# Two stacked graph-attention layers on 8 cores: edge factors, sign sums and row gathers ordered anew around the first tile

## The chip, the cores and the metric

The kernel runs on the 8 cores of one Trainium2 chip. Each core computes 256 of the 2048 output rows, with no exchange between cores. The metric is the device time in microseconds of the slowest core. The engines are TensorE (PE), VectorE (DVE), ScalarE (ACT), GpSimd (POOL) and SyncE (SP), which only issues DMAs.

## What is computed

Two graph-attention layers, each with a residual and a layer norm, over a sparse adjacency matrix of 2048 nodes:

```python
seq = (x @ W_seq).reshape(N, H, DH)              # 16 heads of 32
scores = score1[:, :, None] + score2[:, None, :] # one term of the row, one of the neighbour
attn = softmax(leaky_relu(scores, 0.2) + mask(adj))
hidden = elu(einsum('hij,jhd->ihd', attn, seq) @ W_out + b_out)
x = layernorm(x + hidden)
# second layer: 8 heads of 64, elu, then a net 512-256-128-256-512 with relu
x = layernorm(x + layer1(x, adj))
```

## The kernel before

A core needs the first layer only for the rows that its own 256 rows reach, at most 1024: RT = 8 tiles of 128 rows. Each tile has EC = 6 chunks of 128 edges.

**Projection.** TensorE projects 16 tiles of all rows (`project`, L2407). ScalarE copies each from PSUM banks 0 and 1 (`copy_v`, L1835), SP writes it to the table `rows0` in HBM (L1700). Behind some projections TensorE also makes `starts(q)` (L2452) and `pick(q)` (L2470) of reached tile q, by the dictionaries STARTS_BEHIND and PICKS_BEHIND. At the same time VectorE runs a loop over q: `scan(q)` finds the neighbours in an adjacency row tile (L2073), `own_edges(q-2)` needs `starts`, `own_between(q-3)` (L2102) needs ScalarE's `find_bounds` (L1859, by BOUNDS_BEHIND), `pick_edges` (L2108 to L2117) turns two picked tiles into indices of neighbours. `sum_degrees(q)` on ScalarE (L1850) is a sign sum over 2048 columns that only the check for overfull rows, far behind, needs.

**Edge factors.** `factors()` makes the row terms of all reached rows; for each tile TensorE spreads them over its edges (`row_factors`, L2483) and VectorE adds three parts (`add_factors`, L2146), semaphore `factors_added`. Their PSUM banks are 6 and 7 for even tiles, 4 and 5 for odd.

**The loop over tiles.** For each reached tile t: GpSimd gathers the 768 rows of its edges from `rows0` by six indirect DMAs (`gather_edges`, L1775) into one of GATHERS = 3 slots; VectorE makes scores (`edge_scores`, L2159 to L2161), ScalarE exponentials (`exps`, L1873), VectorE weighs the rows in place (`weigh`, L2168, one `weighted` per chunk) and makes a 0/1 matrix of edges to rows (`join`, L2176); TensorE sums the edges by row (`sum_edges`, L2498 and L2501, semaphore `sum_ready` counts finished tiles); VectorE divides (`normalise`, L2183 to L2187, `hid_made`); TensorE turns the result (`turn_hidden`, L2507) and multiplies by W_out (L2568), ScalarE applies ReLU and exponential (L1947, L1948), VectorE makes residual and norm (L2198 to L2210), TensorE projects for layer two (L2553, L2555).

The order on each engine is written out by hand. In iteration t of VectorE's loop stand: `normalise(t-1)`, `residual(t-2)`, `join(t+1)`, `weigh(t+1)`, `norm(t-2)`, `scores1(t-3)`, `edge_scores(t+2)`. On TensorE: `turn_hidden(t-1)`, `sum_edges(t)`, `second_rows(t-3)`, `turn_x1(t-2)`, `output_rows(t-1)`. GpSimd's `gather_edges(t)` waits as follows: t = 0 for all written rows, t = 1 for all eight `factors_added`, t = 2 for all six `weighted` of tile 0, t from 3 for `sum_ready` t - GATHERS + 1 = t-2, that is for the row sum of tile t-3, whose slot it takes. Behind the loop `own_spot` rows (L1804) and the second layer's rows (L1816) are gathered in the same way, and the net ends the kernel.

## Time and profile before

| | us |
|---|---|
| median of 3 runs | 318.78 (314.02 to 318.94) |
| the profiled execution, whole | 318.24 |
| span of its slowest core (core 3) | 316.5 |
| spans of the eight cores | 305.3 to 316.5 |
| busy: PE, DVE | 235.3 (74%), 180.6 (57%) |
| busy: ACT, POOL | 102.9 (33%), 96.5 (30%) |

The span runs from the first to the last instruction of a core. The page of the profile describes core 3, the slowest; other cores can be asked by number. A row of the timeline gives start, duration, engine, line, operation, what it writes and reads, and in brackets the idle time of its engine ahead of it with what ended it. Rows of equal kind that follow each other are merged (x6).

### The profile page before, as it was taken

To read this page: it belongs to the slowest core of one execution; us is meant where nothing else is said; L and a number is where in the kernel's file an instruction comes from. 1 tells how busy PE (TensorE), PEld (TensorE's weight loads), DVE (VectorE), ACT (ScalarE), POOL (GpSimd) and SP (SyncE) were. 2 spreads that over 40 slices of the span, in tenths; PEclk is the share of its full clock that TensorE was granted. 3 is DMA by queue.
4 is the path that set the end of the run, shared out by engine and by line. 5 is a ranking of instruction groups with operands and counts; after the bars stand their busy time and mean duration, and the time that the engine had idled before them with its cause. 6 is when DMAs were issued, how large, how long until landed. Compare 5 with 4: busy or idle time off the path is not lost.

```text
span 316.5 us, 3244 instructions; the slowest of 8 cores (305.3 to 316.5 us)
## 1 busy us (share of the span) xinstructions
PE 235.3 (74%) x1060; PEld 149.4 (47%) x1060; DVE 180.6 (57%) x543; ACT 102.9 (33%) x172; POOL 96.5 (30%) x103
## 2 busy tenths in 40 slices
PE   0667899998576475694996598989899683296860
PEld 0322644344233164572764375848586373174830
DVE  3167579789823975687725647657443523366341
ACT  1011024465307716622206051525336622001240
POOL 0000251103730725774774207542200002750000
PEclk9999699999969555987799599999999988589796
DMA  7999299989981527675786506224000004670001
GB/s 213 287 314 364 83 345 316 329 272 198 247 265 67 121 84 186 161 214 132 177 240 125 168 0 168 74 86 148 34 0 35 36 34 106 186 214 1 0 0 71
DMA packets 23114, 48.25 MB, mean 152 GB/s; under 512 B 7347, under 2 KB 10419, under 8 KB 21686
## 3 DMA queue, kind: packets, MB, share of 16 engines
q0 software_dynamic: 7232, 26.87, 31.1%
q1 hardware_dynamic: 15718, 21.14, 20.9%
q8 instruction: 9, 0.15, 0.2%
q14 instruction: 11, 0.09, 0.1%
q10 hardware_dynamic: 144, 0.01, 0.0%
HBM read 40.36 MB, written 7.12 MB: 150 GB/s over the span
## 4 chain that ended last, share of the span: by engine, by line
PE 42%; DVE 24%; issue 11%; DMA 7%; POOL 6%; ACT 6%; SPq 1%; POOLq 0%; ACTq 0%; DVEq 0%
PE s_psum L2407 10%; PE s_psum L2568 7%; DMA s_consts<-consts 5%; DVE s_feat L2168 4%; PE s_psum L2553 4%; PE s_psum L2555 4%; PE s_psum L2501 4%; PE s_psum L2498 4%; DVE s_found L2073 3%; POOL s_feat L1775 3%; POOL s_feat L1816 3%; PE s_psum L2507 2%; DVE s_adj_buf L2058 2%; PE s_psum L2625 2%; DMA s_feat<-rows,s_own_spot 1%
## 5 line engine op out<-in xcount | busy, mean ns | idle before, releaser
L2407 PE MATMUL s_psum<-s_w_seq,s_feat 128*128 128x512 f32 x128 | 65.3, 660 | 13.1 <-DMA s_feat<-xT 10.5
L1775 POOL DMA_INDIRECT s_feat<-rows,s_neighbour x48 | 48.4, 1008 | 53.5 <-PE s_psum L2501 13.3
L2407 PEld LDWEIGHTS s_psum<-s_w_seq,s_feat 128*128 128x128 f32 x128 | 25.8, 212 | 42.1 <-issue 27.4
L2498 PE MATMUL s_psum<-s_feat,s_joins 128*128 128x256 f32 x96 | 31.9, 417 | 4.1 <-DVE s_feat L2168 4.1
L2168 DVE TENSOR_TENSOR s_feat<-s_feat 128x512 f32<-128x512 f32 x48 | 29.7, 685 | 5.1 <-ACT s_feat L1873 4.5
L2501 PE MATMUL s_psum<-s_feat,s_joins 128*128 128x272 f32 x96 | 32.3, 421 | 0.0
L2568 PE MATMUL s_psum<-s_w_out,s_places 128*128 128x512 f32 x64 | 30.1, 613 | 0.0
L2198 DVE SCALAR_TENSOR_TENSOR s_eb<-s_eb,s_positive 128x512 f32<-128x512 f32 x8 | 5.5, 691 | 39.0 <-ACT s_eb L1948 34.1
L2498 PEld LDWEIGHTS s_psum<-s_feat,s_joins 128*128 128x128 f32 x96 | 19.6, 212 | 8.2 <-issue 4.1
L1748 POOL DMA_INDIRECT s_adj_buf<-adj,s_node_u x8 | 8.0, 994 | 50.2 <-DVE s_node_u L2067 36.5
L2553 PE MATMUL s_psum<-s_w_second,s_x1T 128*128 128x256 f32 x64 | 20.3, 400 | 3.7 <-ACT s_x1T L1923 3.3
L1835 ACT ACTIVATE s_stage<-s_psum 128x512 f32<-128x512 f32 x16 | 9.4, 596 | 40.5 <-PE s_psum L2407 40.5
L2073 DVE FIND_INDEX8 s_found<-s_consts,s_adj_buf 128x8 uint32<-128x520 f32 x32 | 21.6, 696 | 0.0
L2501 PEld LDWEIGHTS s_psum<-s_feat,s_joins 128*128 128x128 f32 x96 | 20.0, 209 | 3.3
L2555 PE MATMUL s_psum<-s_w_second,s_x1T 128*128 128x272 f32 x64 | 20.9, 407 | 0.0
L2568 PEld LDWEIGHTS s_psum<-s_w_out,s_places 128*128 128x128 f32 x64 | 12.2, 199 | 12.5 <-issue 12.3
L1804 POOL DMA_INDIRECT s_own_spot<-spots,s_spot_row x12 | 11.7, 977 | 14.8 <-PE s_psum L2501 12.1
L2553 PEld LDWEIGHTS s_psum<-s_w_second,s_x1T 128*128 128x128 f32 x64 | 12.4, 200 | 7.1 <-ACT s_x1T L1923 3.8
L1947 ACT ACTIVATE s_positive<-s_psum 128x512 f32<-128x512 f32 x8 | 4.8, 597 | 32.2 <-PE s_psum L2569 23.2
L1850 ACT ACTIVATE s_adj_buf<-s_adj_buf 128x2048 f32<-128x2048 f32 x8 | 15.2, 1902 | 0.0
L2611 PE MATMUL s_psum<-s_feat,s_joins 128*128 128x256 f32 x24 | 8.9, 456 | 7.8 <-DVE s_feat L2349 7.2
L2555 PEld LDWEIGHTS s_psum<-s_w_second,s_x1T 128*128 128x128 f32 x64 | 12.8, 199 | 1.9
(197 smaller groups left out, 357.6 us busy)
## 6 DMA issues: line engine op xcount, KB each, us to landing
rows<-s_stage SPq DMA_DIRECT2D x16, 256.0 KB, 5.0
s_feat<-xT SPq DMA_DIRECT2D x3, 1024.0 KB, 16.6
rows<-s_stage SPq DMA_DIRECT2D x8, 260.0 KB, 2.7
s_adj_buf<-adjT SPq DMA_DIRECT2D x2, 1024.0 KB, 15.0
s_w_seq<-w_seq SPq DMA_DIRECT2D x1, 1024.0 KB, 6.7
s_x_reach<-w_seqT SPq DMA_DIRECT2D x1, 1024.0 KB, 15.1
s_x_reach<-w_headsT SPq DMA_DIRECT2D x1, 1024.0 KB
s_w_out<-w_out SPq DMA_DIRECT2D x1, 1024.0 KB
```

The costliest lines, as they stand in the source:

```text
L1775: nc.gpsimd.indirect_dma_start(rows[:, c, :], None, tables["rows0"], Offset(neighbour[:, t, c:c + 1], 0))\
L1804: nc.gpsimd.indirect_dma_start(own_spot[:, o, c:c + 1], None, tables["spots"], Offset(spot_row[:, 0, o, c:c + 1], 0)).then_inc(own_spots_i ...
L1816: nc.gpsimd.indirect_dma_start(edge_rows(o, ROW1)[:, c, :], None, tables["rows1"], Offset(own_spot[:, o, c:c + 1], 0)).then_inc(own_edges_ ...
L1850: nc.scalar.activation(shares, shares, ACT.Sign, accum_out=degree[:, q:q + 1]).then_inc(degree_made, 1)
L2073: last = nc.vector.max_index(found[:, i * PICKS:(i + 1) * PICKS], const("ones")[:, 0:PICKS], adj_share(q, i))
L2168: nc.vector.tensor_tensor(v, v, rows[:, c, D:ROW0].unsqueeze(2).broadcast_to([P, L0.H, L0.DH]), ALU.mult)\
L2407: last = nc.tensor.matmul(psum[:, t % 2, :], xT_all[:, t, k, :], w_seq[:, k, :], start=(k == 0), stop=(k == KT - 1))
L2498: nc.tensor.matmul(psum[:, 4 + 2 * (t % 2), 0:HALF], joins[:, t % 2, c, :], rows[:, c, 0:HALF], start=(c == 0), stop=(c == EC - 1))
L2501: last = nc.tensor.matmul(psum[:, 5 + 2 * (t % 2), 0:ROW0 - HALF], joins[:, t % 2, c, :], rows[:, c, HALF:ROW0], start=(c == 0), stop=(c = ...
L2553: nc.tensor.matmul(psum[:, 2, 0:HALF], x1T[:, k, :], w_second[:, k, 0:HALF], start=(k == 0), stop=(k == KT - 1))
L2555: last = nc.tensor.matmul(psum[:, 3, 0:HALF + 2 * L1.H], x1T[:, k, :], w_second[:, k, HALF:], start=(k == 0), stop=(k == KT - 1))
L2568: nc.tensor.matmul(psum[:, 1, :], hT[:, k, :], w_out[:, k, :], start=(k == 0), stop=False)
```

## The change

- `gather_edges`: t = 1 waits for three weighed chunks of tile 0 (OWN_GROUP = 3) in place of all factor sums; every t from 2 waits for `sum_ready` t - GATHERS + 2 = t-1, that is for the row sum of tile t-2.
- `factors_ps`: odd tiles take banks 0 and 1, the projection's, in place of 4 and 5; so `row_factors(1)` waits for the last `copy_v`.
- VectorE adds the factors of tiles 0 and 1 ahead of the first scores, of 2 and 3 ahead of the first weighing, of 4 and 5 behind tile 0's weighing and of 6 and 7 behind `edge_scores(1)`. `pick_edges(4)` and `(6)` and `join(1)` move behind as well. TensorE makes `row_factors` 6 and 7 behind `sum_edges(0)`.
- ScalarE: one `sum_degrees` ahead of the first exponentials and one between the two groups, in place of four ahead (2 to 5); 4 to 6 follow.
- `starts(6)` and `(7)` come one projection later, bounds 4 to 7 one earlier, picks come ahead of bounds, `pick(7)` behind `row_factors(0)`.
- `gather_x(0)` comes ahead of the wait for the written scores `a_out`.

```diff
-STARTS_BEHIND = {6: (0,), 7: (1,), 8: (2,), 9: (3,), 10: (4,), 11: (5,), 12: (6,), 13: (7,)}
-PICKS_BEHIND = {10: (0,), 11: (1,), 12: (2,), 13: (3,), 14: (4,), 15: (5, 6, 7)}
-BOUNDS_BEHIND = {8: (0,), 9: (1,), 10: (2,), 11: (3,), 13: (4,), 14: (5, 6), 15: (7,)}
+STARTS_BEHIND = {6: (0,), 7: (1,), 8: (2,), 9: (3,), 10: (4,), 11: (5,), 13: (6,), 14: (7,)}
+EARLY_FACTORS = 6
+PICKS_BEHIND = {10: (0,), 11: (1,), 12: (2,), 13: (3,), 14: (4, 5), 15: (6,)}
+BOUNDS_BEHIND = {8: (0,), 9: (1,), 10: (2,), 11: (3,), 12: (4,), 13: (5, 6), 14: (7,)}
...
-        pair = psum[:, 6 - 2 * (t % 2):8 - 2 * (t % 2), :].rearrange("p b n -> p (b n)")
+        first = (6, 0)[t % 2]
+        pair = psum[:, first:first + 2, :].rearrange("p b n -> p (b n)")
...
                 if t == 1:
-                    pool.wait_ge(factors_added, RT)
-                if t == 2:
-                    pool.wait_ge(weighted, EC)
-                if t >= GATHERS:
-                    pool.wait_ge(sum_ready, t - GATHERS + 1)
+                    pool.wait_ge(weighted, OWN_GROUP)
+                if t >= 2:
+                    pool.wait_ge(sum_ready, t - GATHERS + 2)
...
+            gather_x(0)
             pool.wait_ge(a_out, 16)
...
-            gather_x(0)
             for t in range(RT):
                 gather_edges(t)
...
+                for q in PICKS_BEHIND.get(t, ()):
+                    copy_picked(q)
                 for q in BOUNDS_BEHIND.get(t, ()):
                     find_bounds(q)
-                for q in PICKS_BEHIND.get(t, ()):
-                    copy_picked(q)
...
             list_own()
+            copy_waT(1)
+            copy_picked(RT - 1)
+            copy_wa(1)
             sum_degrees(2)
+            exps(0, first_score, first_exp, slice(0, OWN_GROUP))
             sum_degrees(3)
-            copy_waT(1)
-            copy_wa(1)
-            sum_degrees(4)
-            sum_degrees(5)
-            exps(0, first_score, first_exp, slice(0, OWN_GROUP))
             exps(0, chunks=slice(OWN_GROUP, EC))
-            sum_degrees(6)
+            for q in range(4, RT - 1):
+                sum_degrees(q)
...
-            for q in range(RT + 3):
+            for q in range(RT + 2):
...
-                if q % 2 == 0 and q >= 6:
+                if q in (6, 8):
                     pick_edges(q - 6)
             factors()
+            own_between(RT - 1)
             join(0)
+            add_factors(0)
+            add_factors(1)
+            edge_scores(0, first_score, slice(0, OWN_GROUP))
+            add_factors(2)
+            add_factors(3)
+            weigh(0, first_exp, range(OWN_GROUP))
             join(1)
-            pick_edges(RT - 2)
-            for t in range(RT):
-                add_factors(t)
-            edge_scores(0, first_score, slice(0, OWN_GROUP))
-            weigh(0, first_exp, range(OWN_GROUP))
             edge_scores(0, chunks=slice(OWN_GROUP, EC))
             weigh(0, chunks=range(OWN_GROUP, EC))
+            for t in range(4, EARLY_FACTORS):
+                add_factors(t)
+            pick_edges(RT - 4)
+            pick_edges(RT - 2)
             own_edges(RT)
             own_edges(RT + 1)
             own_between(RT)
             own_between(RT + 1)
             edge_scores(1)
+            for t in range(EARLY_FACTORS, RT):
+                add_factors(t)
             normalise(0)
...
-            for t in range(RT):
-                row_factors(t)
+            row_factors(0)
+            pick(RT - 1)
+            row_factors(1)
             add_and_turn_wa(1)
             own_starts()
+            for t in range(2, EARLY_FACTORS):
+                row_factors(t)
...
                 if t == 0:
+                    for n in range(EARLY_FACTORS, RT):
+                        row_factors(n)
                     pick(RT)
                     pick(RT + 1)
```

## Rows read from the trace of the kernel before

**Rows 1.** The spans and granted clocks of the cores, two of the eight

```profile
core 3: 316.5 us, clock 0.872
core 4: 308.8 us, clock 0.879
```

**Rows 2.** Timeline, TensorE of core 4, end of projection: start, busy us

```profile
89.43 0.38 PE L2452 MATMUL s_psum<-s_count,s_consts 128*128 128x1 f32 x2 [3.15 <-DVE s_count L2086]
...
89.67 5.38 PE L2407 MATMUL s_psum<-s_w_seq,s_feat 128*128 128x512 f32 x8
```

**Rows 3.** Page part 5, sum_degrees: count, busy us, mean ns, idle

```profile
L1850 ACT ACTIVATE s_adj_buf<-s_adj_buf 128x2048 f32<-128x2048 f32 x8 | 15.2, 1902 | 0.0
```

**Rows 4.** The timeline, ScalarE of core 4, the first exponential

```profile
120.19 0.23 ACT L1873 ACTIVATE s_feat<-s_score 128x48 f32<-128x48 f32 x1
```

**Rows 5.** The timeline, VectorE of core 4, the eight factor sums

```profile
109.43 5.96 DVE L2146 TENSOR_REDUCE s_edge_factors<-s_psum 128x192 f32<-128x576 f32 x8
```

**Rows 6.** The timeline, GpSimd of core 4, gathers of edge rows

```profile
102.64 0.95 POOL L1775 DMA_INDIRECT s_feat<-rows,s_neighbour  x1 [6.91 <-DMA rows<-s_stage]
...
133.75 0.94 POOL L1775 DMA_INDIRECT s_feat<-rows,s_neighbour  x1 [0.30 <-issue]
...
182.03 1.35 POOL L1775 DMA_INDIRECT s_feat<-rows,s_neighbour  x1 [7.19 <-PE s_psum L2501]
...
183.68 0.95 POOL L1775 DMA_INDIRECT s_feat<-rows,s_neighbour  x1 [0.30 <-issue]
```

**Rows 7.** Timeline of core 3: second layer's gathers and their readers

```profile
266.95 0.96 POOL L1816 DMA_INDIRECT s_feat<-rows,s_own_spot  x1 [0.91 <-DMA rows<-s_stage]
...
273.30 0.18 DVE L2343 TENSOR_TENSOR s_score<-s_feat,s_psum 128x24 f32<-128x24 f32 x1 [5.68 <-DMA s_feat<-rows,s_own_spot]
...
278.36 0.18 DVE L2343 TENSOR_TENSOR s_score<-s_feat,s_psum 128x24 f32<-128x24 f32 x1 [2.27 <-DMA s_feat<-rows,s_own_spot]
```

**Rows 8.** The same of core 7

```profile
255.61 0.96 POOL L1816 DMA_INDIRECT s_feat<-rows,s_own_spot  x1 [0.93 <-DMA rows<-s_stage]
...
266.32 0.18 DVE L2343 TENSOR_TENSOR s_score<-s_feat,s_psum 128x24 f32<-128x24 f32 x1 [1.43 <-DMA s_feat<-rows,s_own_spot]
```

**Rows 9.** Timeline, VectorE of core 4: scores, the normalising behind

```profile
146.39 0.26 DVE L2159 TENSOR_TENSOR s_score<-s_feat,s_edge_factors 128x96 f32<-128x96 f32 x1 [2.09 <-issue]
...
185.73 0.25 DVE L2159 TENSOR_TENSOR s_score<-s_feat,s_edge_factors 128x96 f32<-128x96 f32 x1
...
187.03 0.69 DVE L2187 TENSOR_TENSOR s_stage<-s_psum,s_rec 128x512 f32<-128x512 f32 x1
```

**Rows 10.** Timeline, TensorE of core 4: row sums' ends (L2501), turns (L2507)

```profile
138.67 0.62 PE L2501 MATMUL s_psum<-s_feat,s_joins 128*128 128x272 f32 x2
...
148.44 1.12 PE L2507 MATMUL s_psum<-s_consts,s_stage 128*128 128x128 f32 x4 [5.40 <-DVE s_stage L2187]
...
156.19 0.61 PE L2507 MATMUL s_psum<-s_consts,s_x_reach 128*128 128x128 f32 x4
...
180.65 0.62 PE L2501 MATMUL s_psum<-s_feat,s_joins 128*128 128x272 f32 x2
...
190.06 0.66 PE L2507 MATMUL s_psum<-s_consts,s_stage 128*128 128x128 f32 x4
...
210.26 0.62 PE L2501 MATMUL s_psum<-s_feat,s_joins 128*128 128x272 f32 x2
```

**Rows 11.** Core 4 by stretch: busy us, granted clock, DMA share, GB/s

```profile
148.40:156.30 7.90, 7.86 (x29) 6.48 (x30) 7.69 (x16) 2.26 (x4) 5.43 (x5) 0.75 0.76 181
...
156.30:211.00 54.70, 51.99 (x215) 36.57 (x214) 33.45 (x78) 22.67 (x35) 26.29 (x26) 1.00 0.57 134
```

**Rows 12.** The timeline of core 3, tiles 1 to 6

```profile
139.93 0.62 PE L2501 MATMUL s_psum<-s_feat,s_joins 128*128 128x272 f32 x2
...
167.02 0.60 ACT L1947 ACTIVATE s_positive<-s_psum 128x512 f32<-128x512 f32 x1 [8.99 <-remote]
...
218.33 0.62 PE L2501 MATMUL s_psum<-s_feat,s_joins 128*128 128x272 f32 x2
```

More of the change, by code:

```diff
@@ L2269, in _ @@
             split_bias()
-            for q in range(RT + 3):
+            for q in range(RT + 2):
                 if q < RT:
                     scan(q)
-                if 2 <= q < RT + 2:
+                if q >= 2:
                     own_edges(q - 2)
@@ L2478, in row_factors @@
                 if t == 1:
-                    pe.wait_ge(picked_copied, RT)
+                    pe.wait_ge(v_copied, T)
                 if t >= 2:
@@ L2492, in sum_edges @@
                 if t == 0:
+                    pe.wait_ge(picked_copied, RT)
+                if t == 1:
                     pe.wait_ge(factors_added, RT)
-                    pe.wait_ge(picked_copied, RT)
                 pe.wait_ge(joins_made, t + 1)
```

## The prediction

> **What bounds the kernel now.** I read the spans of the cores first, then the chain of waits, then the timelines of one core around each edit. Core 3 ends last, 7.7 us behind core 4 [rows 1]. That gap is mostly one accident: ScalarE of core 3 stands idle 8.99 us ahead of a ReLU in the loop, its releaser named only as remote, and I put about 6 us of the 7.7 down to it [rows 12]. So the steps are worked out on core 4, which has no such hole, and carried to core 3 at the end. The reader should see two stretches. Ahead of the first row sum, engines hand over in a chain: last projected tiles, written rows, gather of tile 0, factors, scores, exponentials, weighing. Behind it eight tiles run in a loop whose length TensorE sets: the row sum of tile 4 ends at 181.27 (180.65 + 0.62), that of tile 6 at 210.88, so 14.8 us each [rows 10]. I write S(t) for the end of tile t's row sum.
>
> **The early stretch.** Three things are late in it. TensorE stands 3.15 us at starts(7), behind project(13), and project(14) then takes 5.38 us [rows 2]. VectorE sums factors of all eight tiles in one run of 5.96 us before the first score [rows 5]. ScalarE takes sum_degrees(4) and (5), 1.9 us each, ahead of the first exponential at 120.19 although the score, behind the sums' end at 115.4, is ready by 116 [rows 3, 4]. The change addresses all three.
>
> Worked through on core 4, by the durations before: project(14) runs directly behind project(13), but ScalarE now waits for bounds 5 and 6 ahead of copy_v(14), and pick(5) holds TensorE until about 92.4. So project(15) ends near 98, and the stall has moved more than it has gone. I take 0.9 us earlier for the last written row; if TensorE keeps its clock, 2.6. The gather of tile 0 then starts at 101.7 instead of 102.64 [rows 6]. Its first three pieces land 6.35 us after the first issue (273.30 - 266.95), all six after 11.4 [rows 7], so at 108 and 113. VectorE has by then added only two tiles of factors and waits. The first exponential falls at 108.8, the first three weighings end near 112, the last three at 116, where they ended at 125.2 before. S(0) comes some 8.5 us sooner, near 120.
>
> Most of this is given back before S(1). The work that left the front (four factor sums at 5.96/8 = 0.75, two pick_edges at 1.5, four of the eight own-list steps) stands now between weigh(0) and edge_scores(1); ScalarE has sum_degrees(4) to (6) at 1.9 us ahead of find_bounds(8), so bounds 9 is there only near 124.5. The gather of tile 1, released by the third weighing at 112, lands near 124 too. So edge_scores(1) runs at 125.0 instead of 129.4, two factor sums (1.5) follow, and normalise(0) ends at 128.5 instead of 131.4. S(1) is 2.9 us earlier, which I take; the bounds are 0 (a slower gather 1) and 5.
>
> The first x gather, put ahead of the wait for a_out, costs GpSimd nothing: it was idle there for 19 us. It adds 1 MB (4 x 128 rows of 2 KB) to busy DMA queues; at the 134 to 181 GB/s of [rows 11] that is 6 to 8 us of traffic, ahead of the written scores. Factors() may start up to a few us later; its cover is the wait for the gather of tile 0 until 108, 11 us past factors() at 97. The new PSUM banks of the odd factors (0 and 1) need v_copied 16, met by then. Picks ahead of bounds shift ScalarE by 0.25 us. All three are costed at nothing.
>
> **The gathers of the loop.** This is the term that decides. Before, tile t's gather (t from 3) waits for sum_ready t-2, the row sum of tile t-3, whose slot it takes over. The change asks for t-1, the row sum of tile t-2: one whole tile later, with the third slot empty meanwhile. On VectorE edge_scores(t+2) stands ahead of normalise(t), and TensorE's turn_hidden(t) and the row sum of t+1 are queued behind normalise(t). So a loop closes: S(t), gather of t+2, its scores, normalise(t), turn, row sum t+1. Its length:
> - S(4) to GpSimd's first issue: 182.03 - 181.27 = 0.76 [rows 6, 10].
> - First issue to all six landed and VectorE awake: 11.4 and 10.7 in the second layer (278.36 - 266.95, 266.32 - 255.61), 12.6 in the loop itself (146.39 - 133.75), [rows 6 to 9]. The row widths differ by 1.5%. I take 11.2, for one gather alone on the queue is nearer to the second layer's.
> - Start of the scores to the end of normalise: 187.03 + 0.69 - 185.73 = 1.99 [rows 9].
> - Wake: 148.44 against the normalise ahead of it, 0.05.
> - turn_hidden and row sum: at full clock 14.8 - (190.06 - 181.27) = 6.0; behind an idle time of 5.40 us 7.9 (148.44 to about 156.35, just behind the turn at 156.19) [rows 10]. In that stretch the granted clock is 0.75, against 1.00 in the 55 us behind it [rows 11], so a part of it ran at 1.2 GHz. TensorE will be idle 14.0 - 8.1 = 5.9 us in each tile (after S it has 8.1 us of its own: 8.79 less its 0.7 us wait), so I take 7.9.
>
> Sum: 0.76 + 11.2 + 1.99 + 0.05 + 7.9 = 21.9 us a tile in place of 14.8. The normalising ends 14.0 us after S(t); the turn was at 8.79. It holds for S(1) to S(6), five tiles: gathers 3 to 7 gate them. Gather 2 waits for S(0) = 120 and lands near 133, ahead of its use at 135: hidden. Tile 7 has no gather behind it and keeps its length, and so does everything behind S(6); own_spot gathers and gather_x(1) fit into GpSimd's idle time.
>
> Core 3: S(1) = 139.93 + 0.62 = 140.55, less 2.9 = 137.65; plus 5 x 21.9 = 109.5 gives S(6) = 247.15, where it was 218.33 + 0.62 = 218.95 [rows 12]. That is 28.2 us later. Core 3's accidental 6 us are inside the old distance; in the new loop a ReLU late by that much has some 10 us before residual() needs it, so they are not added again. Span 316.5 + 28.2 = 344.7. Core 4 by the same sum: 136.4 + 109.5 = 245.9 against 210.88, so 343.8. The profiled execution took 318.24, 1.74 over its span, so 346.4; the median of the runs is 318.78, 0.5 above, and I say 347.
>
> In [rows 6] the sixth issue starts 6.65 us after the first (1.65 + 4 x 1.25). The Trainium skill (DMA: Bandwidth & Descriptors, section "Anatomy of one DMA — SWDGE (gpsimd) path") fits a GpSimd DMA as 2.0 us plus bytes over 436 GB/s, 2.6 us for these 270 KB, as an estimate; a gather would then land in 9.3 us, the tile would take 20.0, and the sum would be 337. The landings of [rows 7, 8] are later than that by 1.4 to 2.1 us, and I go by them.
>
> **The rivals.**
> 1. The loop closes, but shorter: gathers land in 10.7 us [rows 8] or less since nothing else is on the queues, and TensorE keeps 2.4 GHz. 0.76 + 10.7 + 2.04 + 6.0 = 19.5 a tile, 97.5 for five; with the front 2 us better still, S(6) of core 3 is 233, and the time 332. For it: that the clock falls rests on a single stretch. Against: that stretch itself [rows 10, 11]. Chance 0.18.
> 2. The loop closes and is longer: 12.6 to landing and 8.5 for turn and sum, 23.9 a tile; 5 x 2.0 more, and nothing won in front: 360. Against: nothing else is gathered at the time. Chance 0.10.
> 3. The other side: gathers are still covered, because their rows are there before VectorE comes to the scores. The point from which it decides is 8.79 - 0.76 - 1.99 = 6.0 us from first issue to landing. Then the front alone counts: 318.8 - 2.9 = 316, or 310 if it keeps the 8.5 us of S(0). Against: the sixth piece is not even issued before 6.65 us [rows 6]. Chance 0.04.
> 4. The two cancel: half the loss, because VectorE's wait for rows overlaps a wait that was there, and 8 us won in front. 5 x 2.5 - 8 gives 323. Chance 0.04.
>
> **How the numbers follow.** Forecast 0.64, rivals 0.18, 0.10, 0.04, 0.04. The range reaches from rival 1's 332 into rival 2, to 356. What a measurement of this kernel tells from no change is about 2%, 6.4 us. Slower: 0.93; same 0.04; faster 0.03.
>
> **What would show it.** In the changed profile: the last weighing of tile 0 ends 8 to 10 us earlier, S(1) 2 to 4 earlier. From then on GpSimd's gather starts 0.8 us behind each row sum of the tile before the last; VectorE's score line L2159 or its successor waits for DMA of the edge rows, 3 us and more, once per tile; row sums stand 20 to 24 us apart up to tile 6 and 14.8 behind it; TensorE's clock has dips at each turn. It is wrong if row sums stay 15 us apart, or if scores wait for nothing.

## The result: 356.06 us, and the profile after

The changed kernel takes 356.06 us in the median of 4 runs (355.15 to 359.48), the kernel before 318.27 us beside it (4 runs, 314.02 to 318.94). The ratio is 1.129, 95% interval 1.112 to 1.146: slower by 38 us, where 28 were forecast. The profiled execution took 355.15 us, 1.85 over its span of 353.3. In some executions of either kernel the cores of one die run at a lower granted clock and end later; they stand in the medians of the experiments below, so those are read by their cycles first, and a ratio is given only where one was measured without them.

The spans of the cores in the changed kernel, against [rows 1]:

```profile
core 3: 339.4 us, clock 0.861
core 4: 346.4 us, clock 0.843
...
core 6: 353.3 us, clock 0.841
```

Core 3, the last before, is the first now; core 6 ends last (310.3 before). The prediction took core 3's gap in [rows 1, 12] for an accident of that execution. That isn't borne out: on the three chips of the experiments below the kernel before was timed 21 times more, and core 1 or core 3 ended last in 19 of them. What holds these two cores up there is not shown. I read core 6 for the total and core 4 for the early steps.

**The early stretch.** Timelines of core 4 in the changed kernel, TensorE, then GpSimd, ScalarE and VectorE (start us, busy us, engine, line, what, idle before it and its releaser), against [rows 2 to 6]:

```profile
92.61 6.18 PE L2415 MATMUL s_psum<-s_w_seq,s_feat 128*128 128x512 f32 x8
...
102.39 0.96 POOL L1775 DMA_INDIRECT s_feat<-rows,s_neighbour  x1 [12.97 <-DMA rows<-s_stage]
...
113.34 0.95 POOL L1775 DMA_INDIRECT s_feat<-rows,s_neighbour  x1 [3.74 <-DVE s_feat L2168]
...
109.49 0.24 ACT L1873 ACTIVATE s_feat<-s_score 128x48 f32<-128x48 f32 x1 [4.83 <-DVE s_score L2161]
...
108.77 0.21 DVE L2159 TENSOR_TENSOR s_score<-s_feat,s_edge_factors 128x48 f32<-128x48 f32 x1 [7.02 <-DMA s_feat<-rows,s_neighbour]
...
114.38 1.90 DVE L2168 TENSOR_TENSOR s_feat<-s_feat 128x512 f32<-128x512 f32 x3 [0.31 <-ACT s_feat L1873]
...
124.61 0.56 DVE L2102 TENSOR_TENSOR s_owner<-s_bounds 128x768 bf16<-128x768 bf16 x1 [1.09 <-issue]
125.09 0.25 DVE L2159 TENSOR_TENSOR s_score<-s_feat,s_edge_factors 128x96 f32<-128x96 f32 x1
...
127.72 0.69 DVE L2187 TENSOR_TENSOR s_stage<-s_psum,s_rec 128x512 f32<-128x512 f32 x1
```

The last projected tile ends at 98.79 (98 was said), the gather of tile 0 starts at 102.39 (101.7), the first exponential at 109.49 (108.8), tile 0 is weighed at 116.28 (116), the bounds of the own list let VectorE go on at 125.09 (125.0), and tile 0's normalising ends at 128.41 (128.5). What was won in front, some 9 us, has shrunk to 3 there, as worked out ahead.

**The loop.** Timelines of core 6 in the changed kernel: GpSimd's first issues of gathers 5, 6 and 7, VectorE's scores of tiles 4, 5 and 7 and one normalising, and TensorE's turn and the last matmuls of a row sum, against [rows 6, 9, 10]:

```profile
184.67 0.94 POOL L1775 DMA_INDIRECT s_feat<-rows,s_neighbour  x1 [9.82 <-PE s_psum L2510]
...
207.70 0.94 POOL L1775 DMA_INDIRECT s_feat<-rows,s_neighbour  x1 [15.84 <-PE s_psum L2510]
...
230.83 0.94 POOL L1775 DMA_INDIRECT s_feat<-rows,s_neighbour  x1 [15.94 <-PE s_psum L2510]
...
174.51 0.26 DVE L2159 TENSOR_TENSOR s_score<-s_feat,s_edge_factors 128x96 f32<-128x96 f32 x1 [13.87 <-DMA s_feat<-rows,s_neighbour]
...
196.74 0.26 DVE L2159 TENSOR_TENSOR s_score<-s_feat,s_edge_factors 128x96 f32<-128x96 f32 x1 [8.37 <-issue]
...
198.05 0.69 DVE L2187 TENSOR_TENSOR s_stage<-s_psum,s_rec 128x512 f32<-128x512 f32 x1
...
246.89 0.26 DVE L2159 TENSOR_TENSOR s_score<-s_feat,s_edge_factors 128x96 f32<-128x96 f32 x1 [12.28 <-issue]
...
198.79 1.11 PE L2516 MATMUL s_psum<-s_consts,s_stage 128*128 128x128 f32 x4 [7.15 <-DVE s_stage L2187]
...
206.32 0.62 PE L2510 MATMUL s_psum<-s_feat,s_joins 128*128 128x272 f32 x2
```

Follow one tile. Row sum 4 ends at 206.94 (206.32 + 0.62). GpSimd, which had stood still for 15.84 us, issues gather 6 at 207.70, 0.76 later. Before, at this place, GpSimd's gather was released by a row sum too [rows 6], but by one a tile older, and VectorE found its rows there without any wait (185.73 in [rows 9]). Now VectorE waits for the rows of every tile from 3 to 7, 7.7 to 13.9 us on core 6. Only one of these five waits is put down to the DMA by name; the others read "issue", which means that the profile shows no event that ended them. The time from GpSimd's first issue to the score is what identifies them: 196.74 - 184.67 = 12.07 here, and between 10.3 and 13.1 us for gathers 3 to 6 on all cores. Behind it follow scores and normalise (196.74 to 198.74, 2.00), and turn and row sum (198.79 to 206.94, 8.15).

The same core by stretch, from row sum to row sum, then 7 us of idleness and the turn with its row sum (us, then busy time of PE, PEld, DVE, ACT, POOL, granted clock, DMA share, GB/s), against [rows 11]:

```profile
161.90:183.90 22.00, 11.52 (x42) 7.95 (x41) 9.07 (x20) 5.33 (x8) 9.46 (x10) 0.77 0.46 122
183.90:206.90 23.00, 15.85 (x58) 11.45 (x58) 9.77 (x23) 5.82 (x9) 5.67 (x6) 0.85 0.34 82
206.90:230.10 23.20, 16.72 (x59) 12.12 (x58) 9.55 (x22) 5.82 (x9) 5.67 (x6) 0.78 0.33 82
230.10:257.60 27.50, 16.38 (x58) 11.80 (x57) 10.39 (x30) 5.82 (x9) 13.21 (x14) 0.75 0.47 126
257.60:271.30 13.70, 13.70 (x59) 9.93 (x58) 4.55 (x12) 5.54 (x8) 3.78 (x4) 1.00 0.06 20
...
198.80:207.00 8.20, 8.20 (x30) 6.83 (x30) 7.37 (x14) 2.26 (x4) 0.00 (x0) 0.73 0.00 0
```

TensorE has about 14 us of work in a tile and takes 22 to 23 us, 27.5 in the fifth; the last cycle, which waits for no gather, is 13.7. In the turn and row sum the mean granted clock is 0.73 of 2.4 GHz, so a part of them ran at 1.2 GHz. The page's 40 slices, 8.8 us each, show the same on core 6: the turns of the five cycles start in slices 18, 20, 23, 26 and 29, and these read 5, 5, 6, 6 and 5 tenths:

```profile
PEclk9999698999985858759589697696599999669896
```

One table helps with all that follows. It is worked out from the timelines, as a mean over the eight cores: S(1), the end of row sum 1; from there to S(6), five cycles; the last cycle to S(7); the rest of the span; the mean time of turn and row sum in sums 2 to 6.

```
kernel                          S(1)   S(1)-S(6)   last   rest   turn+sum
before                          139.1    72.6      14.8   82.3     6.4
changed                         137.4   114.3      13.7   82.1     8.1
changed, repeated (below)       138.0   114.1      13.7   81.1     8.1
waits as before                 137.4    70.4      14.8   81.5     6.1
waits alone                     140.3   116.1      13.7   80.9     8.2
network weights later           140.3   110.8      13.7   82.7     8.3
scores one iteration later      138.2    81.5      17.4   82.0     6.2
14 extra matmuls, 5 iterations  137.9   112.4      19.8   81.6     7.4
the same, weights later         137.7   105.7      20.1   82.7     7.1
10 extra matmuls, 4 iterations  137.5   112.6      13.7   82.1     7.4
first three gathers free        138.0    67.9      14.8   82.0     6.2
one late gather                 140.4    80.3      14.8   81.9     6.8
waits as before, second chip    141.1    71.0      14.8   82.1     6.2
```

The whole loss stands in one column: +41.7 us between S(1) and S(6). S(1) itself is less certain than its mean: from before to changed it comes 7.8 us earlier on core 3 and 1.9 later on core 7.

### The profile page after: what moved, and what is told of

Its sections match the earlier page's. It is cut to its first block, busy times and chain, and to the rows that moved or that the text cites. A ratio compares the mean times of both kernels' runs of the same rounds, so it can differ in the third digit from the quotient of the medians.

```text
span 353.3 us, 3243 instructions; the slowest of 8 cores (339.4 to 353.3 us)
## 1 busy us (share of the span) xinstructions
PE 237.0 (67%) x1060; PEld 151.6 (43%) x1060; DVE 180.3 (51%) x543; ACT 103.3 (29%) x172; POOL 94.5 (27%) x103
## 4 chain that ended last, share of the span: by engine, by line
PE 38%; issue 19%; DMA 16%; DVE 14%; POOL 6%; ACT 2%; SPq 2%; POOLq 0%; DVEq 0%; ACTq 0%
DMA s_adj_buf<-adj,s_node_u 7%; PE s_psum L2510 7%; PE s_psum L2507 7%; PE s_psum L2415 6%; PE s_psum L2580 5%; DMA s_consts<-consts 4%; PE s_psum L2567 3%; PE s_psum L2565 3%; POOL s_feat L1816 3%; PE s_psum L2516 3%; POOL s_feat L1775 2%; DVE s_adj_buf L2058 2%; DVE s_feat L2168 2%; DVE s_found L2073 2%; PE s_psum L2639 2%
## 5 line engine op out<-in xcount | busy, mean ns | idle before, releaser
L1775 POOL DMA_INDIRECT s_feat<-rows,s_neighbour x48 | 46.2, 963 | 89.5 <-PE s_psum L2510 65.1
L2516 PE MATMUL s_psum<-s_consts,s_stage 128*128 128x128 f32 x32 | 8.0, 397 | 48.1 <-DVE s_stage L2187 26.5
L2510 PE MATMUL s_psum<-s_feat,s_joins 128*128 128x272 f32 x96 | 36.1, 464 | 0.0
L2507 PE MATMUL s_psum<-s_feat,s_joins 128*128 128x256 f32 x96 | 36.1, 465 | 0.0
L2159 DVE TENSOR_TENSOR s_score<-s_feat,s_edge_factors 128x96 f32<-128x96 f32 (+1 forms) x9 | 2.2, 246 | 55.6 <-issue 36.5
L2580 PE MATMUL s_psum<-s_w_out,s_places 128*128 128x512 f32 x64 | 28.8, 592 | 0.0
L2516 PEld LDWEIGHTS s_psum<-s_consts,s_stage 128*128 128x128 f32 x32 | 5.1, 197 | 50.1 <-DVE s_stage L2187 27.5
L2507 PEld LDWEIGHTS s_psum<-s_feat,s_joins 128*128 128x128 f32 x96 | 22.4, 243 | 5.3 <-issue 0.2
L2510 PEld LDWEIGHTS s_psum<-s_feat,s_joins 128*128 128x128 f32 x96 | 22.7, 237 | 4.5
L1835 ACT ACTIVATE s_stage<-s_psum 128x512 f32<-128x512 f32 x16 | 9.4, 595 | 39.4 <-PE s_psum L2415 39.4
L1939 ACT ACTIVATE s_stage<-s_psum 128x512 f32<-128x512 f32 x8 | 4.8, 595 | 43.7 <-PE s_psum L2567 43.7
L2580 PEld LDWEIGHTS s_psum<-s_w_out,s_places 128*128 128x128 f32 x64 | 11.7, 190 | 11.6 <-issue 11.5
L1923 ACT ACTIVATE s_places<-s_psum 128x512 f32<-128x512 f32 x8 | 4.8, 596 | 39.8 <-PE s_psum L2516 30.1
```

The costliest lines, as they stand in the source:

```text
L1775: nc.gpsimd.indirect_dma_start(rows[:, c, :], None, tables["rows0"], Offset(neighbour[:, t, c:c + 1], 0))\
L2507: nc.tensor.matmul(psum[:, 4 + 2 * (t % 2), 0:HALF], joins[:, t % 2, c, :], rows[:, c, 0:HALF], start=(c == 0), stop=(c == EC - 1))
L2510: last = nc.tensor.matmul(psum[:, 5 + 2 * (t % 2), 0:ROW0 - HALF], joins[:, t % 2, c, :], rows[:, c, HALF:ROW0], start=(c == 0), stop=(c = ...
L2516: last = nc.tensor.transpose(psum[:, bank, k * P:(k + 1) * P], src[:, k * P:(k + 1) * P], const("ident"))
L2580: nc.tensor.matmul(psum[:, 1, :], hT[:, k, :], w_out[:, k, :], start=(k == 0), stop=False)
```

## Experiments

Each kernel starts from the changed kernel unless it is said otherwise. Kernels of one chip share the runs of the kernel before.

**1. The waits put back.** The waits ahead of the gathers of tile 2 and of tiles 3 and later are those of before; all other edits stay.

```diff
-                if t >= 2:
-                    pool.wait_ge(sum_ready, t - GATHERS + 2)
+                if t == 2:
+                    pool.wait_ge(weighted, EC)
+                if t >= GATHERS:
+                    pool.wait_ge(sum_ready, t - GATHERS + 1)
```

> The changed kernel, only the gathers of tiles 2 to 7 wait as before (tile 2 for the six weighings of tile 0, tile t from 3 for the row sum of tile t-3). Theory (one tile's later release closes the loop of row sum, gather, scores, normalise): the row sums come 15 us apart again and only the gain of the front stays, 2 to 3 us: 314 to 317 us. Rival (the new order of factors, picks and sign sums has a price of its own in the loop): 325 us or more. Rival (the front's 8.5 us survive once the loop is open): 308 to 311.

Measured: 316.57 us in the median (312.15 to 319.4), the kernel before 324.17 beside it. Timelines of core 4: GpSimd's first issues of gathers 6 and 7, VectorE's score of tile 6, TensorE's turn:

```profile
161.65 1.35 POOL L1777 DMA_INDIRECT s_feat<-rows,s_neighbour  x1 [3.33 <-PE s_psum L2512]
...
176.44 1.35 POOL L1777 DMA_INDIRECT s_feat<-rows,s_neighbour  x1 [7.17 <-PE s_psum L2512]
...
180.14 0.25 DVE L2161 TENSOR_TENSOR s_score<-s_feat,s_edge_factors 128x96 f32<-128x96 f32 x1
...
169.68 0.66 PE L2518 MATMUL s_psum<-s_consts,s_stage 128*128 128x128 f32 x4
```

Gathers are 14.8 us apart, scores wait for nothing, and a turn takes 0.66 instead of 1.11 us: the loop of before. GpSimd still waits 7 us for a row sum; that wait is harmless because the rows it brings are wanted a tile later. With these lines put back the loss is gone: S(1) to S(6) takes 70.4 us.

**2. The waits alone**, put into the kernel before with nothing else changed.

```diff
                 if t >= GATHERS:
-                    pool.wait_ge(sum_ready, t - GATHERS + 1)
+                    pool.wait_ge(sum_ready, t - GATHERS + 2)
```

> The kernel before, only the gathers of tiles 3 to 7 wait for the row sum of tile t-2 in place of t-3; nothing else is changed. Theory: five tiles of 22 to 23 us in place of 14.8, so 35 to 42 us over before: 353 to 360. Rival (the loss needs the new front, which has DMA and VectorE work collide): under 335.

Measured: 360.13 us (353.61 to 366.61) on the same chip as experiment 1. S(1) is about where it was before (140.3 and 139.1 us in the mean), and S(1) to S(6) takes 116.1 us. GpSimd on core 6, first issues of gathers 4 to 6:

```profile
156.48 0.95 POOL L1775 DMA_INDIRECT s_feat<-rows,s_neighbour  x1 [13.65 <-PE s_psum L2501]
...
179.25 0.95 POOL L1775 DMA_INDIRECT s_feat<-rows,s_neighbour  x1 [10.57 <-PE s_psum L2501]
...
200.60 0.95 POOL L1775 DMA_INDIRECT s_feat<-rows,s_neighbour  x1 [14.14 <-PE s_psum L2501]
```

They are 21 to 23 us apart with the whole early stretch of before. One index makes the loss in this kernel; experiments 1 and 2 together say that the early edits have next to no part in it.

**3. The network's weights later.** In the fifth cycle SyncE loads the network's weights behind the second rows of tile 2, right into gather 7. Here they wait for the second rows of tile 5.

```diff
-NET_BEHIND = 2
+NET_BEHIND = 5
```

> The changed kernel with the net's weights (1.5 MB) issued behind the sixth tile's rows of the second layer in place of the third's (NET_BEHIND 5 for 2). Theory (they share the DMA engines with the gather of tile 7, which took 16 us to land in core 6 where the others took 11 to 12): that gather lands in 11 to 12 us, S(6) - S(5) falls from 27 to 22 to 23 us, and the time by 4 to 5: 351. Rival (the reads of own_spot behind gather 7, or the gather itself, hold it up): no change, 356.

Measured: 352.32 us (348.56 to 356.68), on the chip of experiments 1 and 2. Timelines of core 6, first SyncE's queue in the changed kernel:

```profile
234.68 0.32 SPq L1719 DMA_DIRECT2D rows<-s_stage  x1
235.05 1.45 SPq L1724 DMA_DIRECT2D s_b<-b  x3
236.54 0.43 SPq L1724 DMA_DIRECT2D s_w<-w3T  x1
...
238.01 0.43 SPq L1728 DMA_DIRECT2D s_w_seq<-w1T  x1
238.48 1.67 SPq L1729 DMA_DIRECT2D s_w_seq<-w4T  x1
```

and gather 7 and its score with the weights later:

```profile
232.08 0.95 POOL L1775 DMA_INDIRECT s_feat<-rows,s_neighbour  x1 [15.97 <-PE s_psum L2510]
...
243.52 0.26 DVE L2159 TENSOR_TENSOR s_score<-s_feat,s_edge_factors 128x96 f32<-128x96 f32 x1 [7.67 <-issue]
```

First issue to score is 11.44 us here against 246.89 - 230.83 = 16.06 in the changed kernel. Over the eight cores the mean for gather 7 falls from 15.1 to 10.9 us, while gathers 3 to 6 stay at 10.8 to 11.4. The spot gathers that GpSimd issues right behind gather 7 are there in both, so they are not the cause. S(1) to S(6) is 3.5 us shorter. In the total the 4 us can't be told apart, since the changed kernel wasn't timed on that chip.

**4. The scores one iteration later.** The waits stay late, but edge_scores(t+2) no longer stands ahead of normalise(t) on VectorE; the loop worked out in the prediction is cut at its other end.

```diff
                 if 0 <= t - 1 < RT:
                     join(t + 1)
+                if t >= 2 and t + 1 < RT:
+                    edge_scores(t + 1)
...
-                if 1 <= t and t + 2 < RT:
-                    edge_scores(t + 2)
```

> The changed kernel, its late gather waits kept, but on VectorE edge_scores(t+2) of iteration t stands one iteration later, behind normalise(t) and join and ahead of weigh. Theory (the loss comes from VectorE's order, normalise standing behind a wait for rows): normalise runs at once, the gather has 20 us of cover, row sums come 15 to 16 us apart: 316 to 322 us. Rival (TensorE starves for rows of the gather itself, or the DMA queue needs the 22 us): 345 or more.

Measured: 328.31 us (324.0 to 334.32), between the two: behind a first cycle of 10 to 12 us and a second of 19 to 22 the others are 15 to 18 us. VectorE on core 6:

```profile
182.99 0.69 DVE L2198 SCALAR_TENSOR_TENSOR s_eb<-s_eb,s_positive 128x512 f32<-128x512 f32 x1 [7.42 <-ACT s_eb L1948]
...
186.35 0.25 DVE L2159 TENSOR_TENSOR s_score<-s_feat,s_edge_factors 128x96 f32<-128x96 f32 x1
```

The scores no longer wait for their rows; VectorE waits for ScalarE's exponential of the output projection instead, ahead of them, and they follow the residual without a gap. So VectorE's order is needed for most of the loss: 8.9 us of it are left between S(1) and S(6) and 2.6 in the last cycle. My expectation of 316 to 322 was too good: scores that stand behind residual() hang on the chain normalise, turn, output projection, exponential, and this is a shorter loop of its own. That is argued from the waits; no run cuts this second loop. The turns run in 6.2 us in the mean, although the gathers are as late as in the changed kernel.

**5. The changed kernel again**, on the chip of experiments 6 to 8.

> The changed kernel itself, unaltered, on the chip on which the next three run, so that they can be set against it and not only against the kernel before. Every theory expects 353 to 359 us, the cycles from row sum to row sum between tiles 1 and 5 of 21 to 24 us, the fifth 24 to 28 us.

Measured: 355.01 us (353.44 to 356.02), the kernel before 319.67 beside it. The fifth cycle is the longest on all eight cores (24.0 to 28.7 us).

**6. TensorE kept busy.** Fourteen matmuls that nothing reads stand behind output_rows of iterations 2 to 6, ahead of the next turn.

```diff
                 if 0 <= t - 1 < RT:
                     output_rows(t - 1)
+                if 2 <= t <= 6:
+                    for n in range(14):
+                        nc.tensor.matmul(psum[:, 4 + 2 * ((t + 1) % 2), 0:HALF], const("ident"),
+                                         w_out[:, n % KT, 0:HALF], start=True, stop=True)
```

> The changed kernel with 14 matmuls of 128x256 that nothing reads (6.2 us at the rate of the row sums at full clock, 0.44 us each), put behind output_rows of iterations 2 to 6, where TensorE stands idle for some 7 us before a tile's turn; they write the bank of sums that the next tile clears. The theory says that the turn and row sum take 8.4 us instead of 6.0 because TensorE comes out of idleness at its lower clock; kept busy, it should run them at the full clock, so 2.2 us less in each of five cycles, 11 us in all: 343 to 347 us, turn to end of row sum 6.0 to 6.5 us. Rival one, the low clock is the chip's cap on all cores together and not the idleness: turn and row sum stay at 8.4 us and the time at 355. Rival two, the clock rises but the gathers, not TensorE, end last: also 355, with a longer wait of VectorE for its edge rows.

Measured: 357.96 us (355.73 to 382.85), ratio to the kernel before 1.116 (1.106 to 1.125). TensorE on core 6: the extra matmuls, the turn behind them, the end of the row sum; then the same core by stretch, the extra matmuls and the turn with its row sum:

```profile
188.37 6.31 PE L2609 MATMUL s_psum<-s_w_out,s_consts 128*128 128x256 f32 x28
196.47 0.66 PE L2516 MATMUL s_psum<-s_consts,s_stage 128*128 128x128 f32 x4 [1.79 <-DVE s_stage L2187]
...
201.85 0.62 PE L2510 MATMUL s_psum<-s_feat,s_joins 128*128 128x272 f32 x2
```

```profile
188.40:196.40 8.00, 6.28 (x29) 5.20 (x28) 1.85 (x7) 2.48 (x3) 0.25 (x1) 1.00 0.49 90
196.40:202.50 6.10, 6.03 (x29) 5.25 (x30) 5.96 (x12) 2.25 (x4) 0.00 (x0) 1.00 0.01 3
```

Turn and row sum take 202.47 - 196.47 = 6.00 us at a granted clock of 1.00, in place of 8.15 at 0.73. That is the mechanism as expected, and the rival that the low clock is a cap on the whole chip falls. But the total didn't move, and I had expected 343 to 347. Four things took the gain. First, the fills were misplaced by one tile: that of iteration t stands ahead of the turn to row sum t+1, so the five of them precede sums 3 to 7, and sum 2 had none (8.4 us in the mean). Second, of the others only sums 4 and 5 ran at the full clock (6.3 and 6.0 us); sums 3 and 6 took 8.0 and 8.2 us, since VectorE came so late there that TensorE idled again behind the fill (3.77 us before the turn to sum 3 of core 6, 5.64 before that to sum 6). Third, the cycle could not fall below TensorE's own work with the fill in it, 19.8 us; cycles 3 and 4, to sums 4 and 5, were 21.2 and 20.0 us against 22.4 and 21.8 in experiment 5, and the last cycle, which has no idle time, took the fill in full: 19.8 instead of 13.7 us. And fourth, first issue to score took 1.6 us more over the five gathers than in experiment 5, which may be chance or the extra traffic of TensorE; no run tells them apart.

The Trainium skill (TensorE: Matmul & The Clock Gate, section "What's actually happening") says that a throttled clock of 1.2 GHz is the default state and that activity releases it to 2.4 GHz. The turns of 1.11 us behind idleness and of 0.66 us behind the extra matmuls agree.

**7. The same with the network's weights later** (both edits above).

> As the kernel with the 14 matmuls that nothing reads, and the network's weights, that SyncE loads behind the second rows of tile 2, loaded behind those of tile 5. If the two costs that the prediction mis-sized (the clock after idleness, some 11 us; the fifth cycle's collision of the gather with the weight loads, 4 to 5 us) are two separate terms, their savings add: 339 to 343 us. If one hides the other, 343 to 351 us.

Measured: 358.95 us (352.69 to 365.49), where 339 to 343 was expected. S(1) to S(6) is 105.7 us, 8.4 less than in experiment 5, more than the 1.7 of the fill and the 3.5 of the weights taken singly. The last cycle of 20.1 us gives 6.4 of them back. Inside the loop the two savings don't hide each other, but 8.4 us are less than the 12 to 16 expected: sum 2 again had no fill ahead of it and took 8.6 us, and sum 3 took 7.3. And the fill of the last cycle, which has no idle time, was my error in both experiments.

**8. The first gathers free.** The waits of tiles 1 and 2 are left out, the later ones are those of before.

```diff
-                if t == 1:
-                    pool.wait_ge(weighted, OWN_GROUP)
-                if t >= 2:
-                    pool.wait_ge(sum_ready, t - GATHERS + 2)
+                if t >= GATHERS:
+                    pool.wait_ge(sum_ready, t - GATHERS + 1)
```

> The changed kernel with the waits ahead of the gathers of edge rows of tiles 1 and 2 left out altogether, and tile 3's and later ones' waiting for the row sum two tiles back, as in the kernel before. Theory: with the loop cut the time is at 312 to 316 us, and since gather 1 follows gather 0 at once (at some 110 instead of 113.3 us) and its scores waited for it, the first sums may come 1 to 3 us earlier: 310 to 315 us. Rival: the 540 KB of gathers 1 and 2 share the DMA engines with gather 0's last rows and with the last loads of weights, tile 0's scores come later by as much as the gathers gain, and the time is 314 to 319 us, with row sum 0 later than in the changed kernel.

Measured: 311.71 us (310.65 to 342.66), ratio to the kernel before 0.974 (0.966 to 0.982): this version is faster than both kernels, though with that interval a gain of 2% is not clear of the noise. It doesn't come from an earlier S(1), as I had half expected (138.0 us, as in experiment 5). VectorE's first scores on core 4, with the gathers free:

```profile
108.61 0.21 DVE L2157 TENSOR_TENSOR s_score<-s_feat,s_edge_factors 128x48 f32<-128x48 f32 x1 [7.33 <-DMA s_feat<-rows,s_neighbour]
...
125.00 0.25 DVE L2157 TENSOR_TENSOR s_score<-s_feat,s_edge_factors 128x96 f32<-128x96 f32 x1
```

Tile 1's scores run at 125.00 as in the changed kernel (125.09), though its rows were asked for earlier: VectorE's own list ends last there, not gather 1. Nor did the early gathers delay tile 0's scores (108.61 against 108.77). The gain over the kernel before stands between S(1) and S(6), 67.9 against 72.6 us, and in S(1), 1.1 us. Set against experiment 1, which has the old waits of tile 2 and later, cores 4 to 7 gain nothing there (67.8 to 68.5 us here, 67.5 to 68.8 in experiment 1). Cores 1, 2 and 3 do: 67.7, 68.2 and 67.9 against 75.3, 70.7 and 76.4. These are single executions on two chips, and the cause of the long early cycles on those cores is not shown.

**9. A shorter fill**: 10 matmuls, iterations 2 to 5 alone.

```diff
-                if 2 <= t <= 6:
-                    for n in range(14):
+                if 2 <= t <= 5:
+                    for n in range(10):
```

> The changed kernel with 10 instead of 14 matmuls of 128x256 that nothing reads, behind output_rows of iterations 2 to 5 alone. With 14 in iterations 2 to 6 turn and row sum ran at the full clock in their 6.0 us, but the period from row sum to row sum could not fall below TensorE's own work with the fill in it, 19.8 us, and the last cycle, which had no idle time, grew from 13.7 to 19.8 us. With 4.4 us of fill where TensorE stands idle for 7 us and none in the last cycle, the theory (idleness costs 2.2 us per cycle on the path) expects a last cycle of 13.7 us again, turns and row sums of 3 to 6 of 6.0 to 6.6 us instead of 8.0 to 9.1, and 345 to 349 us in place of 355. Rival: 2.7 us of idleness left ahead of the turn are enough to bring the low clock back: turn and row sum 7.5 to 8.5 us, and 352 to 356 us.

Measured: 353.39 us (351.48 to 354.72); the last cycle is 13.7 again, and sums 4 and 5 take 6.6 and 6.0 us. The saving between S(1) and S(6) is 1.5 us, against 6 to 10 expected: sum 2 has no fill ahead of it, and sums 3 and 6 kept the low clock behind 4.4 to 7.6 us of idleness that the fill left over. The time of 353.39 us lies in the rival's range. TensorE on core 3, the fill and the turn behind it, twice:

```profile
165.78 4.58 PE L2609 MATMUL s_psum<-s_w_out,s_consts 128*128 128x256 f32 x20
175.66 1.12 PE L2516 MATMUL s_psum<-s_consts,s_stage 128*128 128x128 f32 x4 [5.30 <-issue]
...
216.14 4.58 PE L2609 MATMUL s_psum<-s_w_out,s_consts 128*128 128x256 f32 x20
222.99 0.66 PE L2516 MATMUL s_psum<-s_consts,s_stage 128*128 128x128 f32 x4 [2.26 <-DVE s_stage L2187]
```

Behind 5.30 us of idleness the turn takes 1.12 us, behind 2.26 us 0.66. How much of the fill helps depends on when VectorE comes, so a fixed fill is a poor remedy; the mechanism is shown, and the price of about 2.1 us per sum too (8.1 against 6.0), but no total that has it all.

**10. One late gather.** All waits as in experiment 1, but gather 5 waits for the later row sum.

```diff
-                    pool.wait_ge(sum_ready, t - GATHERS + 1)
+                    pool.wait_ge(sum_ready, t - GATHERS + (2 if t == 5 else 1))
```

> The changed kernel with the waits ahead of the gathers as they were before the change, and the later wait (row sum of the tile just before) kept for the gather of tile 5 alone. Theory: each late gather closes the loop row sum, gather, scores, turn, row sum for one period and costs that period's excess, 21 to 23 us less 14.8, and nothing else: one cycle (row sum 3 to 4) of 21 to 23 us, all others 14.8, and 6 to 8.5 us more than the kernel with all the waits of before. Rival: one late gather is taken up by the slack of the tiles around it and only a chain of them costs: under 2 us more.

**11. Experiment 1 again**, beside it.

> The changed kernel with the waits ahead of the gathers as before the change, on the chip of the two kernels above, as the one that the kernel with one late gather is compared with, and for an interval against the kernel before. The early work of the change brings row sum 1 some 2 to 3 us ahead and the cycles are 14.8 us: 312 to 317 us. The rival that the early edits are worth nothing on the slowest core expects 316 to 319.

Measured: 330.52 us (327.54 to 332.69) with one late gather, 321.61 us (316.67 to 340.75) without, the kernel before 324.98 (319.67 to 333.68). GpSimd's gather 5 and VectorE's scores behind it, on core 4 of the kernel with one late gather:

```profile
160.20 1.32 POOL L1777 DMA_INDIRECT s_feat<-rows,s_neighbour  x1 [10.96 <-PE s_psum L2512]
...
173.40 0.26 DVE L2161 TENSOR_TENSOR s_score<-s_feat,s_edge_factors 128x96 f32<-128x96 f32 x1 [9.44 <-issue]
...
187.39 0.25 DVE L2161 TENSOR_TENSOR s_score<-s_feat,s_edge_factors 128x96 f32<-128x96 f32 x1
```

One cycle is 22.5 to 26.0 us, the next 13.7 on six cores and 16.6 on two, the others as before; between S(1) and S(6) it costs 80.3 - 71.0 = 9.3 us. Only the 1.1 us that the next cycle is shorter on six cores come back. It is a little more than the 6 to 8.5 expected: turn and row sum behind it take 8.2 us in place of 6.0, as expected, but the first issue to score is 13.2 us on core 4 (13.5 in the mean) where it is 11.4 for gather 5 of the changed kernel. Gather 5 is not alone on the queue here. Gather 6 waits for the same row sum and follows at once, at 168.09; that this is what delays it was not tested. The changed kernel has five such tiles, and its 41.7 us are 8.3 for each.

## Why the prediction was right in its direction and 9 us short

**The direction and the mechanism held.** Gather, scores, normalise, turn and row sum form a closed loop in tiles 1 to 6, and no other part of the span is longer in the mean over the cores. The waits alone make the loss (experiment 2), and without them it is gone (1). It needs VectorE's order too, to the extent that experiment 4 shows. The rest of the span is unchanged (82.1 and 82.3 us), and the last cycle even won 1.1 us, which I had left at 14.8. Rivals 3 and 4 fell with that: no gather of tiles 3 to 7 was read less than 10.3 us after its first issue, where 6.0 would have been covered. (Rival 4's 2.5 us a tile are a third of the 7.1, not the half that it names.) Rival 1 fell too, as no turn inside the loop kept the full clock: turn and row sum took 7.3 us at least.

**The sum on the slowest core.** By the prediction's own terms core 6 would end at 141.0 - 2.9 + 109.5 + 14.8 + 82.5 = 344.9, near the 344.7 that it gave for core 3. It ended at 353.3, 8.4 later. S(1) lies 1.1 later than said, the last cycle is 1.1 and the rest 0.5 shorter; the five cycles took 118.4 instead of 109.5. That is 8.9 more, and with the other three it makes the 8.4. The 8.9 divide so:

- The step that failed most is the landing of "all six", 11.2 us for each of five gathers "for one gather alone on the queue". For gathers 3 to 6 it holds: 10.8 to 11.4 us in the mean over the cores, 11.6 on core 6. Gather 7 took 16.06 us on core 6, 15.1 in the mean, since it is not alone: SyncE's 1.5 MB of network weights start 4 us behind its first piece. Experiment 3 shows this cause. On core 6 this makes 4.9 us for gather 7 and 1.6 for the other four. I had looked for company on GpSimd's queue alone and had moved no transfer of SyncE against the new times. Before, the two did not meet: on core 4 gather 7 was issued from 182.03 on [rows 6] and its score ran at 200.56, and only then, at 201.09, did SyncE come to the weights (the row is below).
- "turn_hidden and row sum ... 7.9" was taken from a single stretch and is 8.4 on core 6, 8.1 in the mean: 2.4 us over five cycles. The cause was the right one, the clock after idleness (experiment 6), but TensorE idles 6.5 to 7.2 us on core 6 ahead of sums 4 and 5, not the 5.9 that I had worked out, 10.1 to 10.5 ahead of sums 2 and 3, and 11.1 where gather 7 is late.
- 0.76 for the issue and 2.0 for scores to normalise came out to the hundredth.

SyncE's queue on core 4 of the kernel before, the first loads of the weights:

```profile
201.09 1.40 SPq L1722 DMA_DIRECT2D s_b<-b  x3
```

In the mean over the cores the five cycles took 114.3 us, 4.8 more than forecast, and gather 7 alone is 3.9 of these; turn and row sum are 1.2, and the other four gathers 0.4 less than forecast together. Most of the rest of the miss is that the slowest core's cycles are 4.1 us longer than the mean: I had added up typical terms for a time that the slowest core sets.

**The front** was right in nearly each of its stations on core 4, and S(1) there came 3.2 us earlier for 2.9. On core 6 it was 1.8 (141.0 to 139.2), in the mean over the cores 1.7, with a spread far wider than that: I had carried one core's gain to all, and that core 4 agrees to 0.3 us is in part luck. And core 3, to which the sum was carried, is behind core 4 in 20 of the 21 other executions of the kernel before, so "accident" was the wrong word. That its lateness would not come through the closed loop was right: its five cycles are 109.6 us, the shortest of all.

**The range.** Its upper end, 356, which the measured 356.06 us just pass, was put inside rival 2, whose 360 stood for a longer landing and a longer turn together. The five cycles came to that in sum, by 8.9 of its 10 us, but not by its terms: most landings were near my own, and one was far longer than rival 2's 12.6. I gave it 0.10 because "nothing else is gathered at the time"; that was true of edge rows and said nothing of plain loads. The landing had been taken nearer the shorter of its rows (11.2, between 10.7 and 12.6), and with a factor of five before each, the range had to hold at least one of them going wrong in full.

**The estimate from a page.** The Trainium skill (DMA: Bandwidth & Descriptors, section "Anatomy of one DMA — SWDGE (gpsimd) path") would have had a gather land in 9.3 us, and the kernel at 337. The first issue to the score takes 10.8 to 11.4 us in the mean for gathers 3 to 6, 15.1 for gather 7, so the measurement decides against the estimate here.

## What to carry to other kernels

Before a buffer's refill is tied to a later event, follow who waits for the refill in program order: if an instruction ahead of that same event's successor is queued behind it on any engine, the latency of the transfer is added to every turn of the loop, and spare time of the gathering queue says nothing. Price the new loop with each turn's neighbours on all DMA queues at their new times, the plain loads too, since a later gather can meet a load that the old times kept apart from it, and in a closed loop the delay is paid in full, some 4 us here. And price a matmul engine that now waits at the rate it has after waiting.

## What the runs showed that I had not expected

A gather of six pieces lands 10.8 to 11.4 us after its first issue, in the mean over the cores, with little else on the queues, and 15.1 us with 1.5 MB of weight loads that start 4 us behind it: it gets about 4 us later, though GpSimd's pieces were issued first or alongside.

On core 3 in experiment 9 a turn ran at the full clock behind 2.26 us of idleness, 0.66 us, and at the lower behind 5.30 us, 1.12 us; idle time that was filled with matmuls that nothing reads gave 6.00 us for turn and row sum instead of 8.15. And without the first two waits ahead of the gathers, which seemed to guard the early transfers, tile 0's scores are no later, and the kernel is 2.6% faster than before (0.974, 0.966 to 0.982), together with the early edits. Which share the free gathers have in it was not told apart; if they have one, it lies on cores 1 to 3 (experiment 8). With the old waits of tile 2 and later it ran at 316.57 beside 324.17 and at 321.61 beside 324.98, on other chips.
